# Thirteen of 39 expert tiles between the last pairs' routing steps, with the expert loop written out

**Profile.** One profiled execution on the slowest core, in us unless ns is written; L12 is line 12 of the kernel. 1 busy time (PEld: TensorE's weight loads), 2 busy tenths in 40 slices (PEclk: granted clock), 3 DMA queues, 4 the chain that ended last, 5 costly groups with the idle time before them and its releaser, 6 DMA issues.

```text
span 246.9 us, 7350 instructions
## 1 busy us (share of the span) xinstructions
PE 189.4 (77%) x2159; PEld 148.9 (60%) x2160; DVE 164.2 (66%) x706; ACT 122.2 (49%) x401; POOL 123.5 (50%) x190
## 2 busy tenths in 40 slices
PE   7476988888987899868798979898989999850000
PEld 2355777676766778554345869787868779640000
DVE  3379899999997769766675535464545655410993
ACT  2245666676664456333304646455545646411851
POOL 4457566565877643757730334344344435360490
PEclk9759999999999569995589999999999999996555
DMA  5674999763324100110112112212121212105423
GB/s 155 191 236 185 362 356 361 293 244 129 88 77 139 35 12 24 45 33 21 58 35 64 44 44 67 65 53 75 45 64 43 75 53 64 45 33 193 158 60 110
DMA packets 21034, 27.37 MB, mean 111 GB/s; under 512 B 2848, under 2 KB 16416, under 8 KB 19984
## 3 DMA queue, kind: packets, MB, share of 16 engines
q1 hardware_dynamic: 18448, 22.23, 27.6%
q0 software_dynamic: 2272, 4.67, 5.7%
q10 hardware_dynamic: 288, 0.14, 0.4%
HBM read 12.40 MB, written 14.63 MB: 109 GB/s over the span
## 4 chain that ended last, share of the span: by engine, by line
PE 48%; DVE 32%; DMA 7%; issue 6%; POOL 4%; ACT 1%; SPq 1%; DVEq 0%; POOLq 0%; ACTq 0%
PE psQ L1156 6%; PE psG L1156 6%; DVE nmax L486 5%; PE psM L1156 5%; PE psG L1143 5%; DVE qbd L500 5%; DVE att L464 5%; PE psG L738 4%; PE psV L682 4%; PE psG L1145 3%; PE psG L1144 3%; DMA ctx<-ctxT 3%; POOL slot_rows L366 2%; PE psA L1130 2%; DVE x_res L1052 2%
## 5 line engine op out<-in xcount | busy, mean ns | idle before, releaser
L911 POOL DMA_INDIRECT y_rows<-y,dst x39 | 37.3, 957 | 58.8 <-DVE y L1012 54.3
L1099 ACT ACTIVATE h<-psG,b_now 128x128 f32<-128x128 f32 x156 | 44.6, 369 | 41.6 <-PE psG L1145 36.1
L366 POOL DMA_INDIRECT slot_rows<-xrow,pos x32 | 31.9, 997 | 8.5 <-issue 8.2
L682 PE MATMUL psV<-vbd,pT_all 128*128 128x136 f32 (+3 forms) x256 | 35.9, 294 | 0.0
L682 PEld LDWEIGHTS psV<-vbd,pT_all 128*128 128x128 f32 x256 | 33.7, 203 | 1.0
L1143 PE MATMUL psG<-xg_hi,w_hi 128*128 128x128 f16 x156 | 30.9, 222 | 0.2 <-issue 0.2
L1145 PE MATMUL psG<-xg_hi,w_lo 128*128 128x128 f16 x156 | 30.5, 219 | 0.0
L1144 PE MATMUL psG<-xg_lo,w_hi 128*128 128x128 f16 x156 | 30.5, 219 | 0.0
L486 DVE TENSOR_REDUCE nmax<-psG 128x16 f16<-128x1024 f32 x16 | 19.6, 1225 | 4.6 <-PE psG L622 4.1
L570 ACT ACTIVATE pT_all<-psG 128x1024 f32<-128x1024 f32 x16 | 16.4, 1024 | 9.0 <-PE psG L644 9.0
L500 DVE TENSOR_SCALAR qbd<-q_parts,cst 128x256 f16<-128x256 f16 x64 | 17.9, 374 | 0.6
(11 more groups left out here) (153 smaller groups left out, 444.0 us busy)
## 6 DMA issues: line engine op xcount, KB each, us to landing
slot_rows<-blank SPq DMA_DIRECT2D x8, 1032.0 KB, 5.9
w_raw<-w_ffn SPq DMA_DIRECT2D x16, 256.0 KB, 3.3
xg_row<-slot_rows SPq DMA_DIRECT2D x39, 64.5 KB, 1.8
w_raw<-y_rows SPq DMA_DIRECT2D x4, 512.0 KB, 5.5
x_sb<-x_rows SPq DMA_DIRECT2D x4, 256.0 KB, 3.4
ctx<-ctxT SPq DMA_DIRECT2D x16, 64.0 KB, 2.8
row_sb<-rows SPq DMA_DIRECT2D x1, 827.5 KB, 6.2
out<-x SPq DMA_DIRECT2D x3, 256.0 KB, 2.3
```

The costliest lines, as they stand in the source:

```text
L366: g.indirect_dma_start(slot_rows, bass.IndirectOffsetOnAxis(pos[:, t, i:i + 1], 0), xrow[:, t, i, :], None).then_inc(rows_out, 16)
L682: last = t_.matmul(psV[:, P + 34 * hp:P + 34 * upto].rearrange("p (h b c) -> p b h c", b=2, c=17), pT[s2][:, hp // 2, P * (hp % 2):P * (hp ...
L911: g.indirect_dma_start(y_rows, bass.IndirectOffsetOnAxis(dst[u % GROUP][:], 0), y[u % 3][:], None).then_inc(y_out[u % 3], 16)
L1099: last = a.activation(h[r][:, P * c:P * c + P], psH[r][:, P * c:P * c + P], ACT.Gelu, bias=b1_now[r][:, c:c + 1])
```

**Old kernel.**

| | us |
|---|---|
| median of 3 runs | 247.1 (246.31 to 247.38) |
| time of the profiled execution | 249.03 |
| its span | 246.9 |
| TensorE busy (matmul) | 189.4 (77%) |
| VectorE busy | 164.2 (66%) |
| ScalarE busy | 122.2 (49%) |
| GpSimd busy | 123.5 (50%) |

**Task.**

```python
x = x + xattn(layernorm(x), ctx, ctx)          # 16 heads, softmax, output projection
flat = layernorm(x).reshape(-1, 128)           # 2048 tokens
logits = flat @ router_w.T + router_b          # 8 experts
topk_vals, topk_idx = top_k(logits, 2)
topk_w = softmax(topk_vals)
for e in range(8):
    cw = sum(where(topk_idx == e, topk_w, 0))
    y = gelu(flat @ w1[e].T + b1[e])           # 128 -> 512
    y = y @ w2[e].T + b2[e]                    # 512 -> 128
    out += y * cw
x = x + layernorm(out + flat) * ln_w + ln_b
```

**Patch.** The slots of pairs 0 to 9 are counted by step 15. A tile of an expert that is full by then does not depend on later pairs; at least 13 such tiles exist for any routing (`EARLY_TILES`). The total of ten pairs is taken in step 15, an early table of 13 tiles is computed in step 16, and a late one of 26 tiles in step 21. The experts' steps are functions that the pair loop calls: 2 and 3 behind step 17, 4 and 5 in and behind step 18, 6 and 7 with step 19, 8 to 10 with step 20, 11 to 14 behind step 21. The others follow, all written out. In a step, TensorE issues for each of four column blocks the first layer of one tile (3 matmuls) and then the second layer of another (1 matmul). The second layer's output has two PSUM banks instead of three, its sum is made one step later, and the fillers are cut.

```diff
-GAP_FILL = 36
+EARLY_PAIRS = 10
+EARLY_TILES = -(-(2 * P * EARLY_PAIRS - EXPERTS * (P - 1)) // P)
+LATE_TILES = SLOT_TILES - EARLY_TILES
+EARLY_TOTAL_STEP = next(v for v, pairs in BATCHES.items() if EARLY_PAIRS - 1 in pairs)
+
+FFN_WITHIN = {18: (4,), 19: (6,), 20: (8,)}
+FFN_BEHIND = {17: (2, 3), 18: (5,), 19: (7,), 20: (9, 10), 21: (11, 12, 13, 14)}
+FIRST_LATE_STEP = 15
...
-            psX=psA, psH=[psG[:, g] for g in range(3)], psY=[psG[:, 3], psQ, psM],
+            psX=psM, psH=[psG[:, g] for g in range(3)], psY=[psG[:, 3], psQ],
...
             for v in range(PAIRS + LAST_STAGE):
                 step(v, v)
+                for f in FFN_BEHIND.get(v, ()):
+                    ffn(f)
...
+                if v == EARLY_TOTAL_STEP + 1:
+                    early_table()
...
+                for f in FFN_WITHIN.get(v, ()):
+                    ffn(f)
...
+                if v == EARLY_TOTAL_STEP:
+                    early_fills()
+                if v == PAIRS + LAST_STAGE - 1:
+                    late_table()
...
-                if PAIRS <= v < PAIRS + 5:
+                if PAIRS <= v < PAIRS + 2:
                     pe.wait_ge(lo_ready, 2 * PAIRS)
                     for _ in range(FILL_TAIL):
...
-            for _ in range(GAP_FILL):
-                t_.matmul(psG[:, 0, :], warm[:, 0:P], warm[:], start=True, stop=True)
-            tensor_experts(pe)
+            ffn, late = tensor_experts(pe)
+            steps(step, ffn)
+            late()
...
-        for v in range(FIRST):
-            step(v, v, 0)
-        with engine.Fori(0, (LAST - FIRST) // GROUP) as i:
-            for k in range(GROUP):
-                step(i * GROUP + (FIRST + k), FIRST + k, i)
-        for v in range(LAST, end):
-            step(v, v, 0)
+        for v in range(FIRST_LATE_STEP, end):
+            step(v)
...
+            if t == 0:
+                sp.wait_ge(rows_known, 1)
+                ahead = [first_of(k) for k in range(GROUP)]
+                sp.wait_ge(rows_out[0], 16 * 2 * EARLY_PAIRS)
+            if t == EARLY_TILES:
+                sp.wait_ge(rows_known, 2)
+                ahead += [first_of(t + k) for k in range(LATE_AHEAD)]
+                sp.wait_ge(rows_out[1], 16 * 2 * (PAIRS - EARLY_PAIRS))
...
+            if runs(v, OUT_LAG):
+                r_y, ro = (v - OUT_LAG) % 2, (v - OUT_LAG) % 3
+                expert_o = expert_of(expert_codes, v - OUT_LAG)
+                pe.wait_ge(gelu_ready, v - (OUT_LAG - 1))
+                if v >= OUT_LAG + 2:
+                    pe.wait_ge(y_ready, v - (OUT_LAG + 1))
+
+            for c in range(FC):
+                f = slice(P * c, P * c + P)
+                if runs(v, 3):
                     w1_hi = w_hi[:, bass.ds(expert, 1), f].rearrange("p a f -> p (a f)")
                     w1_lo = w_lo[:, bass.ds(expert, 1), f].rearrange("p a f -> p (a f)")
                     t_.matmul(psH[r][:, f], w1_hi, xg_hi[r][:], start=True, stop=False)
                     t_.matmul(psH[r][:, f], w1_hi, xg_lo[r][:], start=False, stop=False)
-                    last = t_.matmul(psH[r][:, f], w1_lo, xg_hi[r][:], start=False, stop=True)
-                last.then_inc(h_ps, 1)
+                    last_h = t_.matmul(psH[r][:, f], w1_lo, xg_hi[r][:], start=False, stop=True)
+                if runs(v, OUT_LAG):
+                    last_y = t_.matmul(psY[r_y][:, 0:D], h[ro][:, f],
+                                       w2[:, bass.ds(expert_o, 1), f].rearrange("p a f -> p (a f)"),
+                                       start=c == 0, stop=c == FC - 1)
```

More of the change, by code:

```diff
@@ L263, in xattn_moe_kernel, with steps @@
         block = stack.enter_context(nc.Block())
-        def steps(engine, step):
+        def steps(step, ffn):
             for v in range(PAIRS + LAST_STAGE):
                 step(v, v)
+                for f in FFN_BEHIND.get(v, ()):
+                    ffn(f)
         def runs(v0, lag, steady):
@@ L397, in step @@
                     scatter(t)
+                for f in FFN_WITHIN.get(v, ()):
+                    ffn(f)
+                if v == PAIRS + LAST_STAGE - 1:
+                    for t in SCATTERS[PAIRS + LAST_STAGE]:
+                        scatter(t)
+            ffn, late = pool_experts(pool)
             rstd_of(0)
             normalise(0, 0, False)
[L401 to L404, removed]
+            steps(step, ffn)
+            late()
         @block.vector
@@ L527, in step @@
                     place(BATCH_NO[v], BATCHES[v])
+                if v == EARLY_TOTAL_STEP:
+                    early_fills()
+                if v == PAIRS + LAST_STAGE - 1:
+                    late_table()
+            early_fills, early_table, late_table, ffn, late = vector_experts(dve)
             dve.wait_ge(pool_const, 1 + 4 * SLOTS)
-            steps(dve, step)
-            vector_experts(dve)
+            steps(step, ffn)
+            late()
         @block.scalar
@@ L593, in step @@
                     a.copy(nmT[s1][:], mT).then_inc(mT_sb, 1)
-            steps(act, step)
-            act.wait_ge(bias_in, 16)
-            scalar_experts(act)
+                for f in FFN_WITHIN.get(v, ()):
+                    ffn(f)
+            ffn, late = scalar_experts(act)
+            steps(step, ffn)
+            late()
         @block.tensor
@@ L668, in slots_before @@
                     pe.wait_ge(att_ready, PAIRS)
-                if v == PAIRS + 5:
+                if v in (EARLY_TOTAL_STEP, PAIRS + 5):
                     t_.matmul(psV[:, TOTAL_AT:TOTAL_AT + EXPERTS], ones16, both[b % 2][:, 0, :], start=True, stop=False)
-                    t_.matmul(psV[:, TOTAL_AT:TOTAL_AT + EXPERTS], ones16, both[b % 2][:, 1, :], start=False, stop=True)
+                    for j in range(len(pairs)):
+                        t_.matmul(psV[:, TOTAL_AT:TOTAL_AT + EXPERTS], ones16, both[b % 2][:, 1 + j, :], start=False,
+                                  stop=j == len(pairs) - 1)
                 count_before(t_, psV[:, SLOT_AT:SLOT_AT + len(pairs) * EXPERTS], both[b % 2], before16, ones16, len(pairs)
@@ L733, in step @@
                     last.then_inc(pv_ps, 1)
-            steps(pe, step)
-            for _ in range(GAP_FILL):
-                t_.matmul(psG[:, 0, :], warm[:, 0:P], warm[:], start=True, stop=True)
-            tensor_experts(pe)
+            ffn, late = tensor_experts(pe)
+            steps(step, ffn)
+            late()
 def experts(nc, stack, x1, top, w_hi, w_lo, row_sb, col_sb, b1_sb, slot_rows, rows_out, y_rows, out, totals, totals_ps, last_top,
-            psX, psH, psY, w2, w2_in, y_back, weighted, mixed, normed, scaled):
+            lo_split, bias_in, psX, psH, psY, warm, w2, w2_in, y_back, weighted, mixed, normed, scaled):
     GROUP = 6
+    LATE_AHEAD = 4
+    X1B_STEPS = (22, 26, 30, 34)
     OUT_LAG = 5
+    SUM_LAG = 6
     CODED = 8
-    CODES = SLOT_TILES - CODED + 1
+    CODE_AT = [min(k, EARLY_TILES - CODED) for k in range(0, EARLY_TILES, CODED)]
+    EARLY_CODES = len(CODE_AT)
+    EARLY_BATCHES = BATCH_NO[EARLY_TOTAL_STEP] + 1
+    CODE_AT += [min(k, SLOT_TILES - CODED) for k in range(EARLY_TILES, SLOT_TILES, CODED)]
     def sb(name, shape, dt=F32):
@@ L771, in experts @@
     room = sb("room", [P, E])
+    early_upto = sb("early_upto", [P, E + 1])
+    early_of = sb("early_of", [P, E + 1])
+    room_behind = sb("room_behind", [P, E])
+    late_of = sb("late_of", [P, E])
+    first_early = sb("first_early", [P, 1])
+    late_count128 = sb("late_count128", [P, LATE_TILES])
     skipped = sb("skipped", [P, SLOT_TILES, E])
@@ L827, in experts, with steps, runs, code_of @@
     stored = sem("stored")
-    FIRST, LAST = 9, SLOT_TILES
-    def steps(engine, step, end):
-        for v in range(FIRST):
-            step(v, v, 0)
-        with engine.Fori(0, (LAST - FIRST) // GROUP) as i:
-            for k in range(GROUP):
-                step(i * GROUP + (FIRST + k), FIRST + k, i)
-        for v in range(LAST, end):
-            step(v, v, 0)
[L841 to L863, removed]
+    def steps(step, end):
+        for v in range(FIRST_LATE_STEP, end):
+            step(v)
+    def runs(v, lag):
+        return 0 <= v - lag < SLOT_TILES
+    def code_of(engine, k):
+        return engine.value_load(e_code[0:1, CODE_AT[k]:CODE_AT[k] + 1], min_val=0, max_val=E ** CODED - 1)
+    def expert_of(codes, t):
+        k = min(k for k in range(len(CODE_AT)) if CODE_AT[k] <= t < CODE_AT[k] + CODED and (t >= EARLY_TILES) == (k >= EARLY_CODES))
+        return (codes[k] >> (3 * (t - CODE_AT[k]))) & (E - 1)
     out_t = out.rearrange("(t p) d -> p t d", p=P)
@@ L871, in sync @@
     def sync(sp):
-        sp.wait_ge(rows_known, 1)
         def first_of(t):
             return sp.value_load(first_row[0:1, t:t + 1], min_val=0, max_val=SLOT_ROWS - P)
-        ahead = [first_of(t) for t in range(GROUP)]
-        sp.wait_ge(rows_out, 16 * 2 * PAIRS)
         for t in range(SLOT_TILES):
+            if t == 0:
[6 more added lines that the diff above has]
```

(205 more changed lines are left out.)

144 lines of the change are left out of this document (67 added, 77 removed).

**After the run.** New time over old: 0.9475, so faster.

The kernel after takes 234.87 us (median of 4 runs, 232.76 to 236.94) beside 247.24 us of before: ratio 0.9475, 95% interval 0.9400 to 0.9549, so 12.4 us less. The profiled execution took 236.94 us with a span of 235.1 us, that of before 249.03 us with a span of 246.9 us. Both lie among the slower executions of their kernels, with a granted clock of 0.5 for about 10 us from 82 us on, and the reciprocal of step 15 stands 0.7 us apart in them, so they are compared with each other.

A forecast was written before the change was run, and what follows sets the result against it. The expert tile stretch, 2.17 us a tile with TensorE 93% busy, was taken to set the end. From 247.1 us, 8.5 (earlier start less what is given back) and 4.5 (loop form) came off: 234 us, range 227.5 to 240.5.

The forecast's parts named there:

- Earlier start: Thirteen tile steps from 109.4 us, before the old start at 130.6: 21.2 us gained at best; early table returns about 3.
- The pairs' own work and crossed waits: Among early tile steps: the pairs' TensorE work gives back another 3 us, crossed in-order waits between engines about 4 us.
- the strongest case for a slower kernel: Thirteen early steps waiting on routing, 4 us each, end at 165 instead of 159 us: kernel 253 us; slower 0.05.
- The stall at the late table: Second table on VectorE, with tile steps queued behind it, stalls TensorE 2 to 3 us.
- Writing out and alternating: Expert loop written out, layers alternating: less TensorE idling, perhaps hidden weight loads, 0.12 us x 39 = 4.5 us gained.

**Why the prediction held, and where three of its terms were wrong.**

The prediction was 234 us, and the kernel takes 234.9 us instead of 247.2. **The main cause is the earlier start of the expert tiles, in time that TensorE spent on fillers and waits.** The first tile starts 16.7 us earlier, and of this lead 6.8 us are left at tile 10. Faster late tiles add 4.6 us. With the same code but all tile steps behind the routing, and the fillers back, the kernel took 248.3 us, no less than before (ratio 1.0118, 1.0014 to 1.0222) and 13.5 us more than the kernel after. How much of the 13.5 us is the overlap with routing is not shown: in that run the fillers end 6 us behind the late table, so up to about 6 us can be the fillers'.

Term by term:

- **Earlier start: at best 21.2 us, less 3 us for the early table.** The sum had thirteen tile steps between 109.4 us and the old start at 130.6 us; eight transposes are there. The first tile is transposed at 113.98 instead of 130.64 us, 16.7 us earlier. The table stands in the chain of step 16 as predicted; steps 16 and 17 take 4.1 us more instead of 3, as TensorE also idles 3.2 us and the next matmuls run slower (eight of them 1.85 instead of 1.09 us).
- **The pairs' own work and crossed waits: 3 + 4 us.** Over-sized. From tile 0 to tile 8, TensorE needed 18.4 instead of 15.5 us, 2.9 us more. Had each early step taken 4 us, which was the strongest case for a slower kernel, these eight would have taken 32 us.
- **The stall at the late table: 2 to 3 us.** This term was wrong: 7.0 us. The prediction saw VectorE's queue as the cause, and missed a wait of TensorE's own: TensorE loads its late expert codes in the first step behind the table, so it waits for the table's last instruction, 5.0 us idle from 134.9 to 139.9 us. The tile after it takes 3.6 us, while the granted clock of the stretch from 140 to 145 us is 0.68. Moving TensorE's wait to where the codes are used gained nothing (one run; 27.9 us from tile 8 to tile 18 in both), since it then waits on VectorE's queue. Cutting the table into pieces between tile steps, too, gained 1.3 us there; then tile 13 waits for the last routed rows, which GpSimd scatters only after tile results that it writes in between.
- **Writing out and alternating: 0.12 us a tile, 4.5 us.** The size holds: 4.6 us over the last 28 tiles (2.08 instead of 2.24 us each). The reason given does not. With the layers one after the other, the kernel took 234.2 us and 2.04 us a tile: alternating brought nothing. Writing out the loop of before gave 1.3 us by the traces. Most of what remains fits the loads of expert codes on TensorE. Before had five among these 28 tiles, after has two (at 144.4 and 147.1 us) and the others ahead of them. A load among dense tiles cost 0.69 us in the kernel after with its loads moved, and 0.8 to 0.95 us in the written-out kernel of before, by rounds of six tiles with and without one. Three loads fewer are then 2.1 to 2.9 us, and 0.4 to 1.2 us of the 4.6 stay open. The times alone don't show this: with its loads taken ahead of the first tile, the written-out kernel of before took 243.7 us instead of 246.1, with overlapping intervals.

On balance, two errors cancel: 4.5 us too little for the late table, and 4.1 us too much for the waits among early tiles. The main mechanism, the earlier start, held, but that the time came so close is luck. The sum is also rounded: by its own terms it leaves 8.2 to 9.2 us and not 8.5, and thirteen steps of 2.17 us are 28 us, not 26. Neither changes the forecast.

The clock behind the stall agrees with the Trainium skill, page "TensorE: Matmul & The Clock Gate", Part 1 (The HAM clock gate): the array's clock is halved after idling and comes back under load. Here TensorE stood idle from 134.9 to 139.9 us. Just behind this, f16 matmuls of 128 columns follow each other at 0.105 us (granted clock 0.51 from 140 to 143.2 us, the level of 1.2 GHz), and from 143.6 us on at 0.055 us (1.00, the level of 2.4 GHz). The page "DMA: Bandwidth & Descriptors", section "Latency and other measured facts", of the Trainium skill gives about 600 ns as the floor of a `tensor_load`. In these traces the instruction itself takes 0.30 us on TensorE's queue, half of that, and the trace decides; a tile with one takes 0.69 us or more longer.

What stays open: what the earlier start is worth with no fillers and no tile step among the routing; how the 7.0 us would divide with GpSimd's scatters issued ahead of the tile results, which was not tried; and why single loads of rows took 3.9 instead of about 2 us in some kernels.

**What to carry to other kernels.**

Where a stage waits for a table over all data, look for the part of the work that no later data can change, and start it in the drain; here the first tile started 16.7 us earlier, and tiles 0 to 8 gave only 2.9 us of it back, though they share their engines with the routing. Before sizing the stall at the second half of such a table, follow every engine's queue to its first wait on it. Here a register load five steps ahead of its use made TensorE wait for all of the table, and with the load moved, VectorE's queue did nearly the same. When one kernel is compared with another, look at the granted clock of the stretches that are the same in both first. Register loads belong where the engine idles anyway, and an instruction order that looks better for weight loads should be measured alone before it is kept.

**What the runs showed of the hardware.**

- A load of one value into a register of TensorE's queue takes 0.30 us by its record, but cost 0.69 us among dense matmuls of the kernel after and 0.8 to 0.95 us in the written-out kernel of before.
- Interleaving f16 and f32 matmuls of 128 columns brought no gain (2.08 us a tile interleaved, 2.04 one layer after the other).
- The same instructions ran at different granted clocks in different executions. From 99 to 102.5 us, in the pair loop, the clock was 0.51 in one kernel and 1.00 in another that is the same up to there, with TensorE busy 3.3 and 3.2 of the 3.5 us. With this and a like stretch at 82 us, step 17 came 2.9 us later.
- Loads of 128 rows of `slot_rows` usually took 1.8 to 2.1 us, single ones 3.9 us, and one such load made a tile 1.3 us longer with six buffers for rows.
